# A dead write behind each gather on GpSimd, and the last groups' softmax amid the spreads in front

## The chip, the core and the metric

The kernel runs on one core of a Trainium2 chip. The metric is the device time of one execution, in microseconds (us). The engines that matter here are TensorE (PE: matmuls and transposes), VectorE (DVE: elementwise work and scans), ScalarE (ACT) and GpSimd (POOL), which in this kernel issues the indirect DMAs. Each engine works off its own list of instructions in order, and semaphores tie the lists together.

## What is computed

A graph attention layer and a mixture-of-experts layer, each on the layer-normalised rows and added to them. There are 3125 nodes of 256 features and 50,000 edges, sorted by target node, with 8 attention heads:

```
h = (x @ W).reshape(N, H, C)
a_src = einsum('nhc,hc->nh', h, att_src);  a_dst = einsum('nhc,hc->nh', h, att_dst)
e = leaky_relu(a_src[src] + a_dst[dst], 0.2)
e = exp(e - segment_max(e, dst)[dst])
alpha = e / (segment_sum(e, dst)[dst] + 1e-16)
out = segment_sum(h[src] * alpha, dst).mean over heads + bias
...
x = x + gat(layernorm(x));  x = x + moe(layernorm(x))      # 8 experts, top 2
```

## The kernel before

The aggregation is done ahead of the projection: for every node and head the alpha-weighted sum of the normalised source rows is built, and W is applied to these sums afterwards (L1217). The edges stand in 392 blocks of 128. Nine groups take them in turn: groups 0 to 6 have 48 blocks, group 7 has 32 and group 8 has 24. Four blocks make a quad, so a group has 12, 8 or 6 quads.

What each engine does for a group:

- GpSimd gathers. One indirect DMA for a block (L780, function `gather`) brings the source rows of its 128 edges, with their scores, into a ring of 96 slots, two groups' worth. From group 2 on each quad's gathers wait until TensorE has used up what stood in these slots. The DMAs have no other wait and follow one another; group 0's are issued in pieces, with 4 DMAs of another table (L870) behind the first 28.
- VectorE runs the softmax over sorted segments. `flags` marks where a target begins and ends; `scores` (L1786) adds the gathered source scores to the target scores, and so waits for the group's gathers and for TensorE's `near_scores` (semaphore `near_done`); `local_softmax` scans (L1799 onward) over pieces of 128 edges; `join_pieces` (L1825 to L1842) joins the pieces that share a target; `bound` reads registers; `divide` (L1818) and `weigh` (L1850 to L1858) make the alphas; `rescale` (L1875) corrects sums that were begun before. `near_hots(g + 1)` (L1608) prepares the next group's table of targets; `spreads` (L1888) writes for each quad the alphas at their targets' places, the weights of the matmul, into a ring of 8 quads.
- TensorE multiplies quad after quad (L1078) and, between quads, does the small matmuls that the next group's softmax needs. These are `near_scores` (L1087), the turn of the scores (L1094), the gathering of the pieces (L1099), the return of their factors (L1104, L1105) and the turn of the alphas (L1111). The tuple `steps` of a group says after which quad each of the last four stands: `(turn, pieces, factors, alphas)`. For group 6 it is (5, 8, 12, 12), and `near_scores` comes after the first quad; each of these steps waits for VectorE.

So while TensorE works on the quads of group g, VectorE writes its spreads and then runs the softmax of group g + 1, and GpSimd is gathering further ahead. Which of them is last sets the pace. After the last quad follow the projection, the router and the experts, which the change doesn't touch.

The order of VectorE's list is this loop:

```
for g in range(GROUPS):
    dve.wait_ge(near_done, g + 1)
    flags(g)                       # 6 also does 7's and 8's
    scores(g); local_softmax(g); join_pieces(g)
    at, cols = bound(g); divide(g); weigh(g); rescale(g, at, cols)
    near_hots(g + 1)
    dve.wait_ge(alphaT_done, g + 1)
    spreads(g)
```

Of the kernel before, what the change touches and what calls it, by code (L numbers as in the profile page):

```python
# [73 lines left out]
def gat_moe_kernel(nc, x, src, dst, W, att_src, att_dst, gnn_bias, router_w, w1, b1, w2, b2, out):  # L74
# [69 lines left out]
    with ExitStack() as ctx:  # L144
# [370 lines left out]
        def kb_of(g):  # L515
            return GROUP_PLAN[g][0]

        def chunks_of(g):
            return GROUP_PLAN[g][1]
# [7 lines left out]
        def got_of(g):  # L527

            return g % 2 if g < GROUPS - 2 else g - GROUPS + 4
# [200 lines left out]
        def _(pool):  # L730
# [41 lines left out]
            pool.sem_inc(consts_ready, 1)  # L772


            def gather(g, first, last):
                for s in range(first, last):
                    if g >= 2 and s % QUAD == 0:
                        pool.wait_ge(block_done, first_of[g] - ROOM + s + QUAD + 1)
                    b = first_of[g] + s
                    pool.indirect_dma_start(rows[:, slot_of(b), :], None, node_table,  # L780
                                            bass.IndirectOffsetOnAxis(idx[:, b:b + 1], 0)).then_inc(got[got_of(g)], 16)

            def gather_far_scores(g):
                pool.tensor_scalar(far_idx[:, 0:blocks_of(g)], dst_far[:, first_of[g]:first_of[g + 1]],
# [179 lines left out]
        def _(pe):  # L964
# [142 lines left out]
            def turn_alpha(g, kb, chunks):  # L1107
                pe.wait_ge(alpha_scan, g + 1)
                to = alpha_bank[:, 0:chunks * kb * H].rearrange("p (c k h) -> p k c h", k=kb, h=H)
                for k in range(kb):  # L1110
                    m = pe.transpose(to[:, k, :, :], buf_X[0:H * chunks, k * BLK:(k + 1) * BLK], ident[0:H * chunks, 0:H * chunks])  # L1111
                m.then_inc(alphaT_done, 1)

            def group(g, quad, slot, ring, size, nxt, steps):

                turn, pieces, factors, alphas = steps

                def softmax_step(done):
                    if done == min(turn, 1):
                        near_scores(g + 1, quad + size // QUAD, kb_of(nxt), chunks_of(nxt))  # L1120
                    if done == turn:
                        turn_scores(g + 1, kb_of(nxt))
                    if done == pieces:
                        gather_pieces(g + 1, chunks_of(nxt))
                    if done == factors:
                        return_pieces(g + 1)
                    if done == alphas:
                        turn_alpha(g + 1, kb_of(nxt), chunks_of(nxt))

                is_far = pe.value_load(far[0:1, bass.ds(g, 1)], min_val=0, max_val=2 * NS)  # L1130
                with pe.If(is_far < 1):
                    for q in range(size // QUAD):
# [22 lines left out]
                                .then_inc(block_done, 1)  # L1155
                        softmax_step(q + 1)
                with pe.Else():
                    before_g = pe.value_load(far_before[0:1, bass.ds(g, 1)], min_val=0, max_val=NB)
                    with pe.Fori(0, size // 2) as s:
                        for e in range(2):  # L1160
                            b = quad * QUAD + (2 * s + e)
                            at = pe.value_load(place[0:1, bass.ds(b, 1)], min_val=0, max_val=MAX_PLACE)
                            start = pe.value_load(home_of[0:1, bass.ds(b, 1)], min_val=0, max_val=NS - 1)
                            more = pe.value_load(extras[0:1, bass.ds(b, 1)], min_val=0, max_val=NS)
                            before = pe.value_load(extra_before[0:1, bass.ds(b, 1)], min_val=0, max_val=NB + NS)
                            in_ring = pe.snap((2 * s + (ring * QUAD + e)) % (SPREAD_RING * QUAD))
                            pe.wait_ge(rescaled, g + 1)
                            pe.wait_ge(far_rows_ready, before_g + 2 * s + (e + 1))
                            pe.wait_ge(acc_free, start + 1)
                            pe.wait_ge(spread_ready, quad + (s // (QUAD // 2)) + 1)  # L1170
                            add_block(at, far_rows[:, e, :], spread[:, bass.ds(in_ring, 1), :]).then_inc(block_done, 1)
                            with pe.If(more > 0):
                                with pe.Fori(0, more) as d:
                                    n = before + d
                                    pe.wait_ge(acc_free, start + d + 1)
                                    pe.wait_ge(extra_ready, n + 2)
                                    for k in range(2):
                                        pe.matmul(columns[:, k, bass.ds(((start + d) % ACC_RING) * 512, HOME * H)],
                                                  far_rows[:, e, k * P:(k + 1) * P], extra[:, bass.ds(n % 2, 1), :],
                                                  start=False, stop=True, skip_group_check=True)  # L1180
                                    pe.drain().then_inc(extra_done, 1)
                            pe.drain().then_inc(far_done, 1)
                    for done in sorted({n for n in (*steps, min(turn, 1)) if n}):
                        softmax_step(done)

            pe.wait_ge(near_ready, 1)
            near_scores(0, 0, GROUP_KB, CHUNKS)
# [5 lines left out]
            with pe.Fori(0, LOOPED // 2) as pair:  # L1193
                for j in range(2):
                    group(2 * pair + j, pair * (2 * per_group) + j * per_group, slot_of(j * GB), j * per_group % SPREAD_RING, GB, 0, (5, 9, 12, 12))
            steps_of = {WHOLE - 1: (5, 8, 12, 12), WHOLE: (2, 6, 8, 8), GROUPS - 1: (0, 0, 0, 0)}
            for g in range(LOOPED, GROUPS):
                if g == GROUPS - 1:
                    pe.drain().then_inc(whole_done, 1)
                group(g, first_of[g] // QUAD, slot_of(first_of[g]), first_of[g] // QUAD % SPREAD_RING, blocks_of(g), min(g + 1, GROUPS - 1),  # L1200
                      steps_of.get(g, (5, 9, 12, 12)))
            pe.wait_ge(in_proj_w, 16 * 2)
            pe.wait_ge(w_router_placed, 1)
            pe.wait_ge(consts_ready, 5)
# [263 lines left out]
        def _(dve):  # L1468
# [409 lines left out]
            def keep_alpha(g):  # L1878
                dve.tensor_copy(alpha[:, first_of[g]:first_of[g + 1], :], alphas_in_bank(g)).then_inc(alpha_ready, 1)

            def spreads(g):
                keep, first_mask, last_mask, hot, ends, inner = masks(g)
                for q in range(blocks_of(g) // QUAD):
                    quad = first_of[g] // QUAD + q
                    if quad >= SPREAD_RING:
                        dve.wait_ge(block_done, (quad - SPREAD_RING + 1) * QUAD + 1)
# [7 lines left out]
                        keep_alpha(g)  # L1894

            for g in range(GROUPS):
                dve.wait_ge(near_done, g + 1)
                if g < GROUPS - 2:
                    flags(g)
                if g == GROUPS - 3:  # L1900

                    flags(GROUPS - 2)
                    flags(GROUPS - 1)
                scores(g)
                local_softmax(g)
                join_pieces(g)
                at, cols = bound(g) if g else (0, ())
                divide(g)
                weigh(g)
                rescale(g, at, cols)  # L1910
                if g + 1 < GROUPS:
                    near_hots(g + 1)
                dve.wait_ge(alphaT_done, g + 1)
                spreads(g)


            def over_part(t):
# [352 lines left out]
```

## Time and profile before

| what | value |
|---|---|
| time, median of 3 runs | 951.34 us (951.01 to 954.57) |
| profiled execution | 959.34 us, of which the span is 957.6 us |
| mean granted TensorE clock in the profiled execution | 0.823 |
| PE busy | 699.7 us (73% of the span) |
| DVE busy | 640.8 us (67%) |
| POOL busy | 573.9 us (60%) |
| ACT busy | 363.9 us (38%) |

Times in rows are microseconds from the start of the span, unless marked ns. A bracket at the end of a row gives the idle time of the engine just before the instruction and what ended it; "issue" is idle time for which the profile shows no wait. An instruction's end can lie a little behind the start of the next on the same engine, since they overlap. The profiled execution is 8.0 us above the median of the runs.

### The profile page before, as it was taken

What the parts mean: (1) busy time and instruction counts of PE and PEld (TensorE: products, weight loads), DVE (VectorE), ACT (ScalarE), POOL (GpSimd) and SP (SyncE); (2) the same over time, 40 slices, a digit from 0 to 9 for tenths busy, and PEclk for the clock granted to TensorE, in tenths of its full rate; (3) what the DMA queues carried; (4) which work ended last, traced back from release to release, by engine and by line L of the source; (5) the groups of instructions that cost most, each with busy time, mean ns of one, the idle gap of its engine ahead of it and who ended that gap; (6) DMA issues with size and microseconds to landing.
All of it is one profiled execution on the core that took longest, in us unless ns stands there. A gap on an engine that the chain in (4) does not pass through costs nothing.

```text
span 957.6 us, 16359 instructions
## 1 busy us (share of the span) xinstructions
PE 699.7 (73%) x3876; PEld 632.7 (66%) x3877; DVE 640.8 (67%) x1829; ACT 363.9 (38%) x795; POOL 573.9 (60%) x613
## 2 busy tenths in 40 slices
PE   4988506376546764567656968699999998889894
PEld 3988406366436754467656958588888877668793
DVE  6727786376683765848678768547777788855562
ACT  3301203485545633333122210024344342867662
POOL 2077777777777777777777730134054153676786
PEclk9655555797778977877578879799999999999997
DMA  9736365887877857676565654199997865577763
GB/s 321 205 97 133 108 149 171 269 288 231 267 240 229 283 183 226 207 219 186 160 182 159 184 165 166 39 334 348 362 341 270 306 245 140 130 135 122 117 93 37
DMA packets 102473, 192.59 MB, mean 201 GB/s; under 512 B 22875, under 2 KB 61070, under 8 KB 101728
## 3 DMA queue, kind: packets, MB, share of 16 engines
q0 software_dynamic: 30176, 69.02, 30.2%
q1 hardware_dynamic: 57616, 80.31, 25.8%
q10 hardware_dynamic: 14576, 42.02, 11.5%
q8 instruction: 46, 0.75, 0.3%
q14 instruction: 59, 0.48, 0.2%
HBM read 129.20 MB, written 64.06 MB: 202 GB/s over the span
## 4 chain that ended last, share of the span: by engine, by line
PE 33%; DVE 19%; POOL 17%; DMA 15%; issue 11%; POOLq 1%; ACT 1%; DVEq 1%; ACTq 1%; SPq 0%; PEld 0%; PEldq 0%
POOL ring L780 15%; PE banks L1217 15%; PE banks L1078 9%; DMA out<-ring 8%; PE banks L1002 4%; DMA ring<-node_table,idx 4%; DVE banks L1496 2%; PE banks L1087 1%; DMA ring<-in_x 1%; PE banks L988 1%; DMA stretch_table<-score_table 1%; PE banks L1257 1%; POOL out L924 1%; PE banks L1094 1%; DVE arena L1818 1%
## 5 line engine op out<-in xcount | busy, mean ns | idle before, releaser
L780 POOL DMA_INDIRECT ring<-node_table,idx x392 | 387.1, 987 | 155.1 <-issue 111.5
L1078 PE MATMUL banks<-arena,ring 128*128 128x160 f32 x1568 | 265.4, 334 | 49.6 <-DVE arena L1888 31.4
L1078 PEld LDWEIGHTS banks<-arena,ring 128*128 128x128 f32 x1568 | 251.6, 217 | 61.1 <-issue 60.4
L1359 ACT COPY arena<-banks 128x400 f32<-128x400 f32 x200 | 88.5, 494 | 325.0 <-PE banks L1078 201.6
L1217 PE MATMUL banks<-ring 128*128 128x264 f32 x544 | 123.1, 387 | 0.0
L1217 PEld LDWEIGHTS banks<-ring 128*128 128x128 f32 x544 | 103.2, 190 | 17.2
L1888 DVE TENSOR_TENSOR arena<-hot,banks 128x640 f32<-128x640 f32 x84 | 64.7, 819 | 62.7 <-PE banks L1078 62.7
L924 POOL DMA_INDIRECT out<-ring x56 | 89.7, 1602 | 27.5 <-DMA out<-ring 17.6
L1257 PEld LDWEIGHTS banks<-ring 128*128 128x128 f32 x448 | 58.5, 197 | 22.2 <-ACT ring L1426 7.3
L1257 PE MATMUL banks<-ring 128*128 128x128 f32 x448 | 63.1, 286 | 12.3 <-issue 4.2
L1270 PE MATMUL banks<-arena,ring 128*128 x224 | 59.6, 389 | 1.9 <-DVE ring L2181 1.5
L1094 PE MATMUL banks<-ident,edge_e 128*128 128x128 f32 x25 | 7.1, 413 | 71.2 <-DVEq L1789 71.2
L1217 PE MATMUL banks<-ring,arena 128*128 128x264 f32 x256 | 58.4, 387 | 0.0
L1363 ACT COPY banks<-zeros 128x400 f32<-128x400 f32 x100 | 50.5, 505 | 10.6 <-ACT arena L1359 9.5
L1217 PEld LDWEIGHTS banks<-ring,arena 128*128 128x128 f32 x256 | 48.6, 190 | 8.1
L2181 DVE SCALAR_TENSOR_TENSOR ring<-banks,job_w,ring 128x256 f32<-128x256 f32 x56 | 27.1, 484 | 39.9 <-DMA out<-ring 24.6
L906 POOL COPY arena<-tags 128x3 f32<-128x3 f32 x21 | 3.9, 187 | 81.3 <-DVEq L2037 80.3
L1094 PEld LDWEIGHTS banks<-ident,edge_e 128*128 128x128 f32 x25 | 4.1, 201 | 72.8 <-DVEq L1789 72.8
L910 POOL DMA_INDIRECT slot_table<-arena,slots x42 | 44.2, 1053 | 12.7 <-issue 11.3
L1379 ACT COPY ring<-ring 128x448 f32<-128x448 f32 x30 | 29.0, 1015 | 55.7 <-DMA ring<-agg_table 46.0
L1365 ACT COPY banks<-zeros 128x400 f32<-128x400 f32 x100 | 49.8, 498 | 0.0
L891 POOL TENSOR_TENSOR ring<-ring,bias_bc 128x256 f32<-128x256 f32 x25 | 19.1, 797 | 40.8 <-DMA ring<-in_x 40.8
(421 smaller groups left out, 1110.8 us busy)
## 6 DMA issues: line engine op xcount, KB each, us to landing
agg_table<-arena ACTq DMA_DIRECT2D x100, 400.0 KB, 3.6
ring<-agg_table SPq DMA_DIRECT2D x25, 1600.0 KB, 10.1
ring<-slot_table SPq DMA_DIRECT2D x56, 130.0 KB, 2.4
ring<-node_table,idx POOLq DMA_INDIRECT x392, 2.9
near_hot<-dst_table SPq DMA_DIRECT2D x28, 192.0 KB, 6.9
ring<-in_x SPq DMA_DIRECT2D x8, 640.0 KB, 11.7
ring<-in_L_gnn_W SPq DMA_DIRECT2D x4, 1024.0 KB, 8.0
arena<-in_L_ffn_w SPq DMA_DIRECT2D x16, 256.0 KB, 8.6
```

What stands on the lines that cost most here:

```text
L780: pool.indirect_dma_start(rows[:, slot_of(b), :], None, node_table, bass.IndirectOffsetOnAxis(idx[:, b:b + 1], 0)).then_inc(got[got_of(g)] ...
L910: pool.indirect_dma_start(slot_table, bass.IndirectOffsetOnAxis(slots[:, k, t:t + 1], 0), tn[t % TN_RING], None).then_inc(sent[t % TN_RING ...
L924: pool.indirect_dma_start(out, bass.IndirectOffsetOnAxis(xs[j % XS_RING][:, D:D + 1].bitcast(I32), 0), ybuf[j % Y_RING], None, bounds_chec ...
L1002: m = pe.matmul(bank[score_bank(a, t)][:, t * n:(t + 1) * n], xT[:, t, k * P:(k + 1) * P], va[:, k, 0:H + NX] if a == 0 else va_of[1][:, k ...
L1078: m = pe.matmul(columns[:, k, bass.ds(at * (UNIT * H), SPREAD * H)], lhs[:, k * P:(k + 1) * P], weights, start=False, stop=True, skip_grou ...
L1217: m = pe.matmul(bank[proj_bank(t)][:, 0:CN], aggt[t % AGG_RING][:, k * H + h, :], W_sb[:, k, h, :], start=(k == 0 and h == 0), stop=(k == ...
L1257: m = pe.matmul(h_bank[j % 2][:, f * P:(f + 1) * P], w1_now[j % 2][:, k, f * P:(f + 1) * P], xsT[j % 2][:, k, :], start=(k == 0), stop=(k ...
L1270: m = pe.matmul(y_bank[j % 2][:, 0:D], h_sb[j % 2][:, f, :], w2_sb[:, bass.ds(e, 1), f, :].rearrange("p e n -> p (e n)"), start=(f == 0), ...
L1359: act.copy(stage[j][:, k * SLOTS * H:(k + 1) * SLOTS * H], views[k]).then_inc(drained, 1)
L1363: act.copy(views[0], zeros[:, 0:1].to_broadcast([P, SLOTS * H]))
L1365: act.copy(views[1], zeros[:, 0:1].to_broadcast([P, SLOTS * H])).then_inc(acc_free, 1)
L1888: dve.tensor_tensor(spread[:, s:s + QUAD, :].rearrange("p s (d h) -> p s d h", h=H), hot[:, q * QUAD:(q + 1) * QUAD, :].unsqueeze(3).to_br ...
```

## The change

There are three edits.

1. `gather` calls a new function `pause()` behind each of its DMAs. It waits for the semaphore `pool_chain` to reach the count given so far, and writes zeros to `job_i` (128 x 56 int32, a tile that is not read after the start), which raises `pool_chain` by one. So write n waits for the signal of write n-1. The gathers themselves get no new wait.
2. `near_hots(g + 1)` stands ahead of `weigh(g)`, for every group.
3. The last two groups' softmax moves. `scores(7)` and `local_softmax(7)` come after 8 of group 6's 12 spreads; the other 4 follow. `near_scores(8)` moves on TensorE from group 7's first quad to the turn of group 7's alphas, inside group 6, whose steps become (3, 7, 10, 11). In group 7 the rescaling stands behind 2 spreads; `scores(8)` comes after 4 spreads, `local_softmax(8)` after all 8.

The diff, without what concerns the branch for far edges, which this data does not take:

```diff
             pool.sem_inc(consts_ready, 1)
 
 
+            def pause():
+
+                pool.wait_ge(pool_chain, count[0])
+                count[0] += 1
+                pool.memset(job_i[:, :], 0).then_inc(pool_chain, 1)
+
             def gather(g, first, last):
...
                     pool.indirect_dma_start(rows[:, slot_of(b), :], None, node_table,
                                             bass.IndirectOffsetOnAxis(idx[:, b:b + 1], 0)).then_inc(got[got_of(g)], 16)
+                    pause()
...
-            def group(g, quad, slot, ring, size, nxt, steps):
+            def group(g, quad, slot, ring, size, nxt, steps, near_at=1, ahead_of_far=0):
...
                 def softmax_step(done):
-                    if done == min(turn, 1):
+                    if turn and done == near_at:
                         near_scores(g + 1, quad + size // QUAD, kb_of(nxt), chunks_of(nxt))
...
                     if done == alphas:
                         turn_alpha(g + 1, kb_of(nxt), chunks_of(nxt))
+                        if nxt == GROUPS - 2:
+                            near_scores(GROUPS - 1, first_of[GROUPS - 1] // QUAD, kb_of(GROUPS - 1), chunks_of(GROUPS - 1))
...
-            steps_of = {WHOLE - 1: (5, 8, 12, 12), WHOLE: (2, 6, 8, 8), GROUPS - 1: (0, 0, 0, 0)}
+            steps_of = {WHOLE - 1: (3, 7, 10, 11), WHOLE: (2, 6, 8, 8), GROUPS - 1: (0, 0, 0, 0)}
+            near_at = {WHOLE: None}
...
-            def spreads(g):
+            def spreads(g, first, last):
                 keep, first_mask, last_mask, hot, ends, inner = masks(g)
-                for q in range(blocks_of(g) // QUAD):
+                for q in range(first, last):
...
             for g in range(GROUPS):
-                dve.wait_ge(near_done, g + 1)
                 if g < GROUPS - 2:
+                    dve.wait_ge(near_done, g + 1)
                     flags(g)
-                if g == GROUPS - 3:
-
-                    flags(GROUPS - 2)
-                    flags(GROUPS - 1)
-                scores(g)
-                local_softmax(g)
+                    if g == GROUPS - 3:
+
+                        flags(GROUPS - 2)
+                        flags(GROUPS - 1)
+                    scores(g)
+                    local_softmax(g)
                 join_pieces(g)
                 at, cols = bound(g) if g else (0, ())
                 divide(g)
-                weigh(g)
-                rescale(g, at, cols)
                 if g + 1 < GROUPS:
                     near_hots(g + 1)
-                dve.wait_ge(alphaT_done, g + 1)
-                spreads(g)
+                weigh(g)
+                quads = blocks_of(g) // QUAD
+                if g < GROUPS - 2:
+                    rescale(g, at, cols)
+                    dve.wait_ge(alphaT_done, g + 1)
+                    if g < GROUPS - 3:
+                        spreads(g, 0, quads)
+                    else:
+                        spreads(g, 0, SPREAD_RING)
+                        dve.wait_ge(near_done, g + 2)
+                        scores(g + 1)
+                        local_softmax(g + 1)
+                        spreads(g, SPREAD_RING, quads)
+                elif g == GROUPS - 2:
+                    dve.wait_ge(alphaT_done, g + 1)
+                    spreads(g, 0, 2)
+                    rescale(g, at, cols)
+                    spreads(g, 2, 4)
+                    dve.wait_ge(near_done, g + 2)
+                    scores(g + 1)
+                    spreads(g, 4, quads)
+                    local_softmax(g + 1)
+                else:
+                    rescale(g, at, cols)
+                    dve.wait_ge(alphaT_done, g + 1)
+                    spreads(g, 0, quads)
```

GpSimd's list around group 0's gathers. `ring` takes the gathered rows, `job_i` is the dead tile. Before:

```order
L770 AFFINE_SELECT beyond<-row_ids 128x2
L780 DMA ring<-node_table,idx 128x264 x28
L870 DMA arena<-stretch_table,stretch_idx 98x160 x4
L780 DMA ring<-node_table,idx 128x264 x32
L803 TENSOR_LOAD far
```

After, around the same 4 DMAs:

```order
L786 DMA ring<-node_table,idx 128x264
L779 MEMSET job_i 128x56
L877 DMA arena<-stretch_table,stretch_idx 98x160 x4
L786 DMA ring<-node_table,idx 128x264
L779 MEMSET job_i 128x56
L786 DMA ring<-node_table,idx 128x264
L779 MEMSET job_i 128x56
```

A write now stands behind every gather, and every gather but the first of a run has a write in front of it; the 4 DMAs of the other table still follow one another.

VectorE's list from group 6's spreads to group 7's softmax. `hot` holds the targets, `edge_e` the scores. Before:

```order
L1608 TENSOR_TENSOR near_hot<-near_hot,near_key 128x1024
L1888 TENSOR_TENSOR arena<-hot,banks 128x640
L1879 COPY arena<-banks 128x384
L1888 TENSOR_TENSOR arena<-hot,banks 128x640 x11
L1786 TENSOR_TENSOR edge_e<-ring,banks 128x16x2x8
L1788 SCALAR_TENSOR_TENSOR edge_e<-edge_e 128x256
L1794 TENSOR_SCALAR arena<-arena 128x257
```

After, 8 spreads and group 7's scores stand ahead of these rows, which begin near the end of its local softmax:

```order
L1822 COPY ends<-arena 128x2
L1823 TENSOR_TENSOR ends<-ends,inner 128x1
L1824 TENSOR_TENSOR piece_in<-chunk_sel,ends 128x96
L1826 TENSOR_SCALAR arena<-arena 128x256
L1828 RECIPROCAL arena<-arena 128x128
L1904 TENSOR_TENSOR arena<-hot,banks 128x640 x4
L1841 COPY piece_all<-banks 8x3x2x16
```

Four spreads stand between the local softmax of group 7 and the joining of its pieces (L1841); before, all 12 stood ahead of its scores.

TensorE's list at the end of group 6. `piece_f` and `fac_diag` are the factors, `near_hot` the table of targets. Before, the three small steps stand together behind the last quad:

```order
L1078 MATMUL banks<-arena,ring 128x160
L1104 MATMUL banks<-piece_f,head_selT 128x33
L1105 MATMUL banks<-fac_diag,ones 128x8
L1111 MATMUL banks<-ident,arena 128x16x8 x2
L1131 UNCONDITIONAL_BRANCH
```

After, the factors stand behind the tenth quad, and the alphas' turn behind the eleventh, here with the last instruction of that quad and the first of the twelfth:

```order
L1085 MATMUL banks<-arena,ring 128x160
L1118 MATMUL banks<-ident,arena 128x16x8 x2
L1094 MATMUL banks<-arena,near_hot 128x32 x6
L1157 REGISTER_ALU x3
L1085 ISA
```

`near_scores(8)` (L1094 of the kernel after) follows the alphas' turn at once, with one more quad of group 6 behind it.

## Rows read from the trace of the kernel before

**Rows 1.** Costliest groups: busy us, mean ns, idle before it and the releaser.

```profile
L780 POOL DMA_INDIRECT ring<-node_table,idx x392 | 387.1, 987 | 155.1 <-issue 111.5
```

**Rows 2.** The gather line's own view: who waited for it, and its landing.

```profile
  DVE edge_e L1786: 35.4, 5
...
DMA to landing us min/median/max: 2.7/2.9/4.7
```

**Rows 3.** GpSimd's timeline, two gathers: start us, us, engine, line, operation, [idle before].

```profile
94.20 0.96 POOL L780 DMA_INDIRECT ring<-node_table,idx  x1 [0.30 <-issue]
...
561.20 0.95 POOL L780 DMA_INDIRECT ring<-node_table,idx  x1 [0.30 <-issue]
```

**Rows 4.** VectorE's timeline, scores of groups 5 and 6.

```profile
433.21 1.12 DVE L1786 TENSOR_TENSOR edge_e<-ring,banks 128x240 f32<-128x240 f32 x4 [7.76 <-DMA ring<-node_table,idx]
...
496.83 0.55 DVE L1786 TENSOR_TENSOR edge_e<-ring,banks 128x384 f32<-128x384 f32 x1
```

**Rows 5.** GpSimd's timeline, DMAs beside COPYs.

```profile
695.07 1.04 POOL L910 DMA_INDIRECT slot_table<-arena,slots  x1 [0.28 <-POOL arena L906]
...
780.53 0.80 POOL L902 DMA_DIRECT2D out<-ring  x1
781.32 0.20 POOL L895 COPY arena<-node_ids_i 128x1 int32<-128x1 int32 x1
781.44 0.30 POOL L895 COPY near_hot<-node_ids_i 128x1 int32<-128x1 int32 x2
781.67 0.78 POOL L902 DMA_DIRECT2D out<-ring  x1
```

**Rows 6.** GpSimd's timeline, the first two writes of zeros.

```profile
0.86 0.31 POOL L738 MEMSET ring<- 128x256 f32 x1 [0.29 <-POOLq L2260]
1.11 0.20 POOL L739 MEMSET ident<- 128x128 f32 x1
```

**Rows 7.** VectorE's timeline, from group 6's spreads to group 7's near table.

```profile
528.52 5.93 DVE L1888 TENSOR_TENSOR arena<-hot,banks 128x640 f32<-128x640 f32 x8
...
544.58 0.69 DVE L1799 TENSOR_TENSOR_SCAN arena<-arena,banks 128x256 f32<-128x256 f32 x1 [0.39 <-PE banks L1094]
...
553.56 0.26 DVE L1808 TENSOR_TENSOR piece_in<-chunk_sel,ends 128x96 f32<-128x96 f32 x1
...
555.05 0.25 DVE L1825 COPY piece_all<-banks 8x96 f32<-8x96 f32 x1
...
560.48 0.40 DVE L1842 TENSOR_SCALAR fac_diag<-ident,piece_f 8x8 f32<-8x8 f32 x1
562.64 0.95 DVE L1818 RECIPROCAL arena<-arena 128x128 f32<-128x128 f32 x1 [1.76 <-issue]
563.63 0.43 DVE L1819 TENSOR_TENSOR banks<-banks,arena 128x256 f32<-128x256 f32 x1
567.83 0.19 DVE L1850 TENSOR_TENSOR piece_out<-banks,chunk_sel 128x32 f32<-128x32 f32 x1 [3.76 <-PE banks L1105]
...
571.40 0.96 DVE L1608 TENSOR_TENSOR near_hot<-near_hot,near_key 128x768 f32<-128x768 int32 x1 [0.16 <-DVE banks L1875]
```

**Rows 8.** TensorE's timeline, groups 6 and 7.

```profile
528.76 4.63 PE L1078 MATMUL banks<-arena,ring 128*128 128x160 f32 x16 [2.82 <-DVE arena L1888]
533.18 2.30 PE L1087 MATMUL banks<-arena,near_hot 128*128 128x32 f32 x16
535.32 8.94 PE L1078 MATMUL banks<-arena,ring 128*128 128x160 f32 x64
...
570.26 0.44 PE L1111 MATMUL banks<-ident,arena 128*128 128x128 f32 x2 [2.54 <-DVE arena L1858]
573.71 4.63 PE L1078 MATMUL banks<-arena,ring 128*128 128x160 f32 x16 [3.01 <-DVE arena L1888]
578.14 1.57 PE L1087 MATMUL banks<-arena,near_hot 128*128 128x32 f32 x12
...
581.80 0.38 PE L1094 MATMUL banks<-ident,edge_e 128*128 128x128 f32 x2
```

More of the change, by code:

```diff
@@ L1157, in group @@
                 with pe.Else():
+                    far_steps = sorted({n for n in (*steps, near_at) if turn and n})
+                    for done in far_steps:
+                        if done <= ahead_of_far:
+                            softmax_step(done)
                     before_g = pe.value_load(far_before[0:1, bass.ds(g, 1)], min_val=0, max_val=NB)
@@ L1182, in group @@
                             pe.drain().then_inc(far_done, 1)
-                    for done in sorted({n for n in (*steps, min(turn, 1)) if n}):
-                        softmax_step(done)
+                    for done in far_steps:
+                        if done > ahead_of_far:
+                            softmax_step(done)
             pe.wait_ge(near_ready, 1)
@@ L1195, in _ @@
                     group(2 * pair + j, pair * (2 * per_group) + j * per_group, slot_of(j * GB), j * per_group % SPREAD_RING, GB, 0, (5, 9, 12, 12))
-            steps_of = {WHOLE - 1: (5, 8, 12, 12), WHOLE: (2, 6, 8, 8), GROUPS - 1: (0, 0, 0, 0)}
+            steps_of = {WHOLE - 1: (3, 7, 10, 11), WHOLE: (2, 6, 8, 8), GROUPS - 1: (0, 0, 0, 0)}
+            near_at = {WHOLE: None}
+            ahead_of_far = {WHOLE - 1: 7}
             for g in range(LOOPED, GROUPS):
@@ L1200, in _ @@
                 group(g, first_of[g] // QUAD, slot_of(first_of[g]), first_of[g] // QUAD % SPREAD_RING, blocks_of(g), min(g + 1, GROUPS - 1),
-                      steps_of.get(g, (5, 9, 12, 12)))
+                      steps_of.get(g, (5, 9, 12, 12)), near_at.get(g, 1), ahead_of_far.get(g, 0))
             pe.wait_ge(in_proj_w, 16 * 2)
```

## The prediction

> **What bounds the kernel now.** I read the page's costliest groups first. GpSimd's 392 gathers (L780) keep it busy 387.1 us, with 155.1 us of idle time in front of them, 111.5 us of it "issue", a wait for nothing that the profile shows [rows 1]. Then I asked that line's own view who waits for it: VectorE's score additions (L1786), 35.4 us in 5 waits. The same answer says that a gather lands 2.9 us after its issue, by the median [rows 2]. Third, GpSimd's timeline: each gather takes 0.95 to 0.96 us and starts 0.30 us after the end of the one before, so one comes every 1.25 us from the first of these rows to the last gather of all [rows 3]. A group of 48 blocks thus takes 60 us of GpSimd, which does nothing else in that stretch. Fourth, VectorE's timeline: group 5's scores start at 433.21 us after 7.76 us of idle time that a gather ends; group 6's, at 496.83, show no wait of that kind [rows 4]. So up to group 5 the gathers' spacing sets the pace, and from group 6 to the last quad the ring of VectorE and TensorE does: softmax, spreads, matmuls.
>
> **The write behind each gather: 392 new instructions on GpSimd.** Their own width is not in the trace, since no 128x56 write stands there. A 128x256 write takes 0.31 us and a 128x128 one 0.20 [rows 6], that is 0.86 ns a column, so 56 columns are worked out to 0.20 − 72 × 0.00086 = 0.14 us. The first two lie 0.25 us apart though the first lasts 0.31, so 0.06 us overlap, and a following instruction would see 0.08 us. What decides is whether these 0.08 to 0.14 us come on top of the 0.30 us gap, lie inside it, or take its place. Three neighbours in the trace bear on it [rows 5]:
> - A COPY behind a DMA starts at the DMA's end: 780.53 + 0.80 = 781.33, the COPY at 781.32. So the gap is no rest that the engine owes after a DMA.
> - A DMA behind plain COPYs starts by the time these end: three COPYs stand between 781.33 and 781.67, and no gap is left. From DMA to DMA that is 0.34 us, though, hardly less than the usual 0.30 and with more work inside.
> - A DMA that must wait for a COPY's result starts 0.28 us after it and takes 1.04 us: GpSimd needs 0.28 us ahead of a DMA when nothing overlaps that time.
>
> The simplest reading of the three is that the 0.28 to 0.30 us are preparation of the next DMA, which runs beside a plain write but not beside another DMA. Then the write sits inside the gap and the spacing stays 1.25 us: cost 0. The bounds: if the gap is peculiar to DMA behind DMA and the write replaces it, each gather gains 0.30 − 0.08 = 0.22 us (0.18 with a little idle time left over); if the preparation starts only when the write is done, each loses 0.08, at most 0.14. I take 0, because the one direct sighting, 0.34 us with 0.34 us of copying inside, is nearest to it, and keep −0.22 and +0.14 for the range.
>
> What the page "GPSIMD Engine Reference" of the Trainium skill says (section 2.1, Instruction dispatch) speaks against the change: each core of GpSimd takes the next instruction as soon as its own share of the one before is finished, out of one queue. By that rule alone, as the Trainium skill has it, the write's share would stand in front of every gather's preparation, and the time would be that of the second rival, 970 instead of 949; the trace agrees in that the 0.34 us at 781.67 are no shorter than a bare gap, and no run here shows a gather behind a write.
>
> **The added wait.** Write n waits for the signal of write n−1. That was given a gather earlier, 1.25 us before, so the wait finds it there: 0. Behind it on GpSimd stands gather n+1, and for the last gather of a group VectorE's scores wait, so a late signal would cost directly; nothing in the rows makes it late.
>
> **The moved softmax.** near_hots(g+1), 0.96 us in the last case and longer for bigger groups, goes ahead of the weights on VectorE. It stood behind the rescaling and ahead of the spreads [rows 7], on the same engine and in the same chain: moved, not saved, cost 0. For group 7 the order changes more. Before: all 12 spreads of group 6 go out, then the scores, and the scan starts at 544.58 [rows 7]. After: 8 spreads, scores once the near scores are there (533.18 + 2.30 = 535.5 [rows 8]), then TensorE turns them after its third quad. That quad ends at 528.76 + 4.63 + 2.30 + 2 × 2.23 = 540.2 (2.23 being a quarter of the 8.94 us that 4 quads take), less the overlap in these ends, so some 539.9. The scan then starts at about 540.4 instead of 544.58, 4.2 us earlier. From scan to pieces took 544.58 to 553.82, 9.24 us, so they are ready at 549.6. Two more operations reach to 550.9 (555.05 − 553.82 = 1.23), and the last 4 spreads (0.74 each, 5.93 over 8) to 553.8. These used to run beside TensorE, and now hold back the join, which needs 5.83 (555.05 to 560.88): the factors come at 559.7, about 1 us earlier than before, not 4.
>
> TensorE has done 7 quads by 539.9 + 4 × 2.23 = 548.8, waits for the pieces to about 550, and ends its tenth quad at about 556.7; it waits 3 us for the factors at its new step 10. VectorE, which no longer waits for TensorE there (3.76 us at 567.83 now), needs 1.76 idle for register loads, 0.95 + 0.43 for the division, 0.96 for near_hots and 2.43 for the weights (567.83 to 570.26, where TensorE takes them): alpha is ready at 566.2 instead of 570.26 [rows 7, 8]. TensorE turns it (0.44), does the near scores of group 8 that it used to do inside group 7 (1.57), and the twelfth quad (2.23 as in a running row of quads, 4.63 as the first one behind a wait), which ends at 570.4 to 572.8. With 1.4 us allowed for the group's start, as long as from the near table's end to the first matmul now (571.40 + 0.96 to 573.71), group 7's first quad begins between 571.8 and 574.2; the row has 573.71 [rows 8]. Two quads later, now without the 1.57 between them, group 8's scores are turned: 578.8 to 581.2 instead of 581.80. From there to the last quad the chain is the old one. Gain 0.6 to 3.0, and I take 2. If the last 4 spreads starve TensorE for longer than worked out, up to 1 us is lost instead.
>
> **Sum.** 0 for the writes, 0 for the wait, 0 for near_hots, −2 for the tail. The profiled execution took 959.34 us (span 957.6), so it would be 957.3. It lies 8.0 us above the median of 951.34; carried over to that, **949.3 us**. A likeliest case's own range is 946 to 952.
>
> **Rivals.**
> 1. *The gap goes (faster).* A plain instruction between two DMAs takes away the 0.30 us, as behind the COPYs at 781.67. Groups 0 to 5 have 288 gathers, 28 of them ahead of the stretches' DMAs, where GpSimd waits for other data anyway; 260 are left. With 0.18 us each, those 260 bring 47 us by group 5's scores, more than all 35.4. So all 35.4 of waits go and no more: VectorE's and TensorE's ring then sets the pace, at about 60 − 35.4 / 5 = 53 us a group against GpSimd's 48 × 1.07 = 51. 951.3 − 35.4 − 2 = **914**. For it: the trace shows no gap where a plain instruction precedes. Against it: it has no case in which DMA to DMA across such an instruction is shorter than 0.30. Half that saving would give 951.3 − 260 × 0.09 − 2 = 926, and 0.03 us a gather still 942.
> 2. *The write comes on top (slower).* Where the next gather's preparation begins only at the write's end, each gather costs 0.08 more. Place: GpSimd's row of gathers, ahead of group 5's scores, whose wait of 7.76 us says that every microsecond there counts. 260 × 0.08 = 20.8, so 951.3 + 20.8 − 2 = **970**. With 0.14 it is 36, or 985. It decides from about 0.03 us a gather: 260 × 0.03 − 2 = 6. Group 7's scores, taken earlier now, would wait for gathers too: the gather before the last 24 starts at 561.20 − 24 × 1.25 = 531.2 and lands by 534.1, only 1.4 ahead of 535.5, which adds up to 4 us. For it: a linked COPY ahead of a DMA did cost 0.28 and a longer DMA. Against it: the DMA at 781.67 shows no gap.
> 3. *The moved softmax does nothing or harm* while the writes are hidden: the four held-back spreads empty TensorE's queue ahead of quad 9, and group 7's alpha comes no earlier: 951 to 953. It is inside the forecast's neighbourhood and no case of its own for the sign.
>
> **Chances.** A measurement of this kernel can tell about 0.5% (4.8 us) from no change. The forecast (gap hides the write) has 0.38, with 0.06 of it faster than 946.6, 0.29 within, 0.03 above 956.1. The gap that goes has 0.36, all of it faster. The write on top has 0.26, with 0.03 too small to tell and 0.23 slower. Together: faster 0.42, same 0.32, slower 0.26. The range has to reach both neighbours: down to 911 (all waits gone and the tail's whole 5), up to 972 (a little past the +0.08 case, since 0.14 is the far bound).
>
> **What would show it.** In the changed kernel's GpSimd timeline: the distance from one gather's start to the next. 1.25 is the forecast, 1.03 to 1.10 the first rival, 1.33 the second; and whether a gather's own 0.95 us changed. On VectorE: the 5 waits for gathers at L1802, still about 35 us, or near 0, or near 55. In the tail: the scan of group 7 near 540.4 while group 6's row of spreads starts at 528.52 as now, TensorE's wait for the factors after its tenth quad near 3 us, and the turn of group 8's scores 0.6 to 3.0 earlier. The forecast is wrong if the spacing moves by over 0.03 us, wrong in the tail only if the spacing stays and the time moves by more than 5 us.

## The result, and the profile after

The changed kernel takes 966.2 us (median of 7 runs, 964.51 to 969.53) against 951.2 us for the kernel before (8 runs). The ratio is 1.0154, with a 95% interval from 1.0129 to 1.0178: some 15 us slower. The forecast was 949.3, so the sign was wrong. The measured time lies inside the range, near the second rival, "the write comes on top".

| what | before | after |
|---|---|---|
| span of the profiled execution | 957.6 us | 967.5 us |
| first gather behind the 4 other DMAs, to the first projection matmul | 92.9 to 623.9: 531.0 us | 92.9 to 629.3: 536.4 us |
| from there to the end | 333.7 us | 338.2 us |
| GpSimd busy | 573.9 us | 637.5 us |
| VectorE's waits for gathers | 35.4 us, 5 times | 28.1 us, 5 times |

The two profiled executions differ by 10 us, while the medians differ by 15: the profile of before was itself 8 us above its median, that of after 3 above. What the change costs is therefore read from ratios of several runs, and the profiles are read for where things stand. Nearer to the median is the profile of the last experiment below, 951.19 us with a ratio of 0.9997: from the same gather to the first projection matmul it shows 523.8 us, and 334.7 behind. Against that profile the changed kernel is 12.6 us longer in the first part and 3.5 in the second.

The groups of the page after, with the columns of [rows 1]:

```profile
L786 POOL DMA_INDIRECT ring<-node_table,idx x392 | 387.6, 989 | 102.7 <-issue 63.3
...
L779 POOL MEMSET job_i<- 128x56 int32 x392 | 64.4, 164 | 0.2
```

The gathers are as long as before. The writes take 164 ns each and start without a gap, and the gathers' idle time fell by 52 us, 12 us less than the 64 us that the writes take. These 12 us lengthen GpSimd's row of gathers. Its timeline shows how, at an inner pair and at the border between groups 2 and 3 (start, length, idle before):

```profile
242.87 0.95 POOL L786 DMA_INDIRECT ring<-node_table,idx  x1 [0.16 <-issue]
243.81 0.16 POOL L779 MEMSET job_i<- 128x56 int32 x1
244.14 0.95 POOL L786 DMA_INDIRECT ring<-node_table,idx  x1 [0.16 <-issue]
245.08 0.17 POOL L779 MEMSET job_i<- 128x56 int32 x1
246.00 1.05 POOL L786 DMA_INDIRECT ring<-node_table,idx  x1 [0.75 <-issue]
```

Where [rows 3] had 0.30 us between two gathers, there is now a write of 0.16 and a gap of 0.16, 0.32 in all. Over the whole row the median distance from start to start is 1.275 us instead of 1.251. At the border it is 246.00 − 244.14 = 1.86 us. The row of before has 1.25 there, as at every border between its groups:

```profile
240.96 0.95 POOL L780 DMA_INDIRECT ring<-node_table,idx  x1 [0.30 <-issue]
242.21 0.95 POOL L780 DMA_INDIRECT ring<-node_table,idx  x1 [0.30 <-issue]
```

What stands at a border is a register load and a branch on the far edges. In the kernel before, GpSimd's list came to the first of these (the load of L803, behind gather 60) at 117.8 us, when the DMA then running was the 48th: it worked 12 gathers ahead. After, the same load comes at 132.8, when the write behind the 59th gather has just ended (132.59 + 0.17): one gather ahead. The later borders are alike, 12 gathers ahead before and 1 after.

```profile
L803 POOLq TENSOR_LOAD <-far x1: 503/503/503, 117.8 to 117.8; - x1
```

```profile
L810 POOLq TENSOR_LOAD <-far x1: 502/502/502, 132.8 to 132.8; - x1
```

(These are two lines' own views, before and after: durations in ns, first and last start in us.) The signal that follows that load releases group 0's scores on VectorE, and these now wait for it. VectorE's timeline before, at groups 0, 1 and 7:

```profile
122.99 0.55 DVE L1786 TENSOR_TENSOR edge_e<-ring,banks 128x384 f32<-128x384 f32 x1
...
186.93 1.12 DVE L1786 TENSOR_TENSOR edge_e<-ring,banks 128x240 f32<-128x240 f32 x4 [8.00 <-DMA ring<-node_table,idx]
...
542.86 0.41 DVE L1786 TENSOR_TENSOR edge_e<-ring,banks 128x256 f32<-128x256 f32 x1
```

And after, at groups 0, 1, 5, 6 and 7:

```profile
134.32 0.56 DVE L1802 TENSOR_TENSOR edge_e<-ring,banks 128x384 f32<-128x384 f32 x1 [12.94 <-POOLq L813]
...
189.66 1.12 DVE L1802 TENSOR_TENSOR edge_e<-ring,banks 128x240 f32<-128x240 f32 x4
...
441.01 1.12 DVE L1802 TENSOR_TENSOR edge_e<-ring,banks 128x240 f32<-128x240 f32 x4 [8.96 <-DMA ring<-node_table,idx]
...
501.49 0.56 DVE L1802 TENSOR_TENSOR edge_e<-ring,banks 128x384 f32<-128x384 f32 x1 [0.93 <-DMA ring<-node_table,idx]
...
544.82 0.42 DVE L1802 TENSOR_TENSOR edge_e<-ring,banks 128x256 f32<-128x256 f32 x1 [6.09 <-DMA ring<-node_table,idx]
```

Three things are to be seen. Group 0 is 11.3 us late, but group 1 only 2.7, and its wait of 8.00 us for gathers is gone: that delay ran into a wait that was there anyway. Group 5 is 7.8 us late and still waits for gathers [rows 4]. And group 7's scores, which did not wait for gathers before, now wait 6.09 us for them, with 4 spreads held behind.

### The profile page after: what moved, and what is told of

The parts are those of the page before. It is cut to its first block, busy times and chain, and to the rows that moved or that the text cites. A ratio compares the mean times of both kernels' runs of the same rounds, so it can differ in the third digit from the quotient of the medians.

```text
span 967.5 us, 16751 instructions
## 1 busy us (share of the span) xinstructions
PE 697.1 (72%) x3876; PEld 628.9 (65%) x3877; DVE 643.8 (67%) x1829; ACT 363.6 (38%) x795; POOL 637.5 (66%) x1005
## 4 chain that ended last, share of the span: by engine, by line
PE 31%; POOL 20%; DVE 20%; DMA 13%; issue 9%; ACT 2%; POOLq 1%; DVEq 1%; ACTq 1%; SPq 0%; PEld 0%; PEldq 0%
POOL ring L786 16%; PE banks L1233 15%; PE banks L1085 9%; DMA out<-ring 7%; POOL job_i L779 3%; DMA ring<-node_table,idx 3%; PE banks L1009 2%; DVE banks L1512 2%; PE banks L1094 1%; DMA agg_table<-arena 1%; DMA ring<-in_x 1%; PE banks L1273 1%; PE banks L995 1%; PE banks L1286 1%; DVE near_hot L1624 1%
## 5 line engine op out<-in xcount | busy, mean ns | idle before, releaser
L779 POOL MEMSET job_i<- 128x56 int32 x392 | 64.4, 164 | 0.2
L1286 PE MATMUL banks<-arena,ring 128*128 x224 | 61.8, 400 | 3.7 <-DVE ring L2219 2.6
L917 POOL DMA_INDIRECT slot_table<-arena,slots x42 | 44.2, 1051 | 12.7 <-issue 11.3
```

The source lines that it names most:

```text
L779: pool.memset(job_i[:, :], 0).then_inc(pool_chain, 1)
L917: pool.indirect_dma_start(slot_table, bass.IndirectOffsetOnAxis(slots[:, k, t:t + 1], 0), tn[t % TN_RING], None).then_inc(sent[t % TN_RING ...
L1286: m = pe.matmul(y_bank[j % 2][:, 0:D], h_sb[j % 2][:, f, :], w2_sb[:, bass.ds(e, 1), f, :].rearrange("p e n -> p (e n)"), start=(f == 0), ...
```

## Experiments

Each runs beside the kernel before on one chip; ratios are to those runs. "Spacing" is the median distance from gather to gather. "Row" is the time from the first gather behind the 4 other DMAs to the last gather of group 5, in the run's profile: 334.0 us in the kernel before.

**The two halves, and how far back a write waits.** Writes alone, on the kernel before:

```diff
+            def pause():
+                pool.wait_ge(pool_chain, count[0])
+                count[0] += 1
+                pool.memset(job_i[:, :], 0).then_inc(pool_chain, 1)
...
+                    pause()
```

> The kernel before with the write and its wait behind each gather, and none of the moves. Theory 1 (the gathers' row): the changed kernel's gathers come every 1.275 us instead of 1.25, and at each group's border 0.4 to 0.7 us more stand between two gathers, since GpSimd no longer works ahead of its DMAs; 260 x 0.025 + 5 x 0.5 = 9 us by group 5's scores. Expects 958 to 964, gathers spaced 1.275, group 0's scores held to about 134 us by the far-score signal behind gather 60. Theory 2 (the moves): the order of the last two groups is what costs. Expects no more than 954 here.

Measured: 964.23 us against 953.4, ratio 1.0104 (1.0076 to 1.0132). Spacing 1.275, most borders between groups at 1.61 to 2.39 us, row 341.8.

The moves alone are the changed kernel with `pause` and its call taken out.

> The changed kernel without the writes and their waits: the moves alone. Theory 1 expects 950 to 953, gathers spaced 1.25, group 0's scores at 123 us. Theory 2 expects 956 or more, with TensorE waiting about 2 us behind group 7's first quad for the rescaling and group 8's scores turned later than in the kernel before.

Measured: 952.28 us, ratio 0.9987 (0.9966 to 1.0008). Spacing 1.251, row 333.1. TensorE does wait 1.95 us behind group 7's first quad, but the whole is no slower. VectorE's and TensorE's timelines, at group 7's scores and at that quad's successor:

```profile
531.27 0.42 DVE L1795 TENSOR_TENSOR edge_e<-ring,banks 128x256 f32<-128x256 f32 x1 [4.45 <-DMA ring<-node_table,idx]
```

```profile
566.25 6.28 PE L1078 MATMUL banks<-arena,ring 128*128 128x160 f32 x32 [1.95 <-DVEq L1885]
```

Here too the scores wait for gathers, but these come as early as in the kernel before. Theory 2 falls: the order by itself doesn't cost. Yet 1.04% and −0.13% make 0.9%, and both together were 1.54%.

Narrow writes, 8 slices of the dead tile by turns:

```diff
+            wrote = [0]
+            def pause():
+                at = wrote[0] % 8 * 7
+                pool.wait_ge(pool_chain, count[0] - min(wrote[0], 7))
+                wrote[0] += 1
+                count[0] += 1
+                pool.memset(job_i[:, at:at + 7], 0).then_inc(pool_chain, 1)
```

> The kernel before with a write of 7 columns behind each gather, in 8 slices of the dead tile by turns, write n waiting for write n-8 (the first eight for what stood before them). If it is the wait for the write just before that keeps GpSimd from working ahead, the borders between groups (0.4 to 0.7 us in the changed kernel) and the late signal to group 0 (134 us) go back to what they were (no border gap, 123 us), and only the write's own share of the spacing is left: 951 to 957. If the write itself does it, all is as in the run with writes of 56 columns.

Measured: 955.07 us, ratio 1.0003 (0.9986 to 1.0021). Spacing 1.257, every border 1.26, row 334.7. The hold, a wait that keeps GpSimd's list from running ahead, no longer shows at the borders, and 392 writes cost nothing that can be measured. It is loosened, not gone: the list runs 6 gathers ahead here, not 12, and group 0's signal comes at 125.4 us instead of 118.8. At an inner pair:

```profile
237.54 0.95 POOL L789 DMA_INDIRECT ring<-node_table,idx  x1 [0.19 <-issue]
238.50 0.12 POOL L782 MEMSET job_i<- 128x7 int32 x1
238.80 0.95 POOL L789 DMA_INDIRECT ring<-node_table,idx  x1 [0.18 <-issue]
```

A write of 0.12 and a gap of 0.18 are again the 0.30 us of the bare row: a short write does lie inside the gap.

The same narrow writes, each waiting for the one just before (`count[0]` in place of `count[0] - min(wrote[0], 7)`):

> The same writes of 7 columns in 8 slices, write n waiting for write n-1. Told apart from the run that waits 8 back by the distance alone: if the distance decides, this is 958 to 964 like the writes of 56 columns, with the border gaps and the signal at 134 us. If the write's width decides, it is nearer to 951.

Measured: 957.35 us, ratio 1.0035 (1.0005 to 1.0064). Spacing 1.257 again, but borders of 1.59 to 2.56, row 339.9. The border between groups 2 and 3 in its timeline:

```profile
239.69 0.95 POOL L789 DMA_INDIRECT ring<-node_table,idx  x1 [0.18 <-issue]
240.63 0.13 POOL L782 MEMSET job_i<- 128x7 int32 x1
241.92 0.95 POOL L789 DMA_INDIRECT ring<-node_table,idx  x1 [1.17 <-issue]
```

So the distance alone brings the gaps at the borders and about 3 us, by the interval 0.5 to 6; it does not bring the 10 us of the wide writes. The time lies just under the 958 to 964 expected if the distance decides: distance and width both matter.

**Why halves that cost 0.9% cost 1.5% together.** First the changed kernel again, with three relatives.

> The changed kernel once more, beside the three that follow. So far the writes alone cost 1.0% and the moves alone gain 0.1%, yet both together cost 1.5%. Theory A (they meet): moved ahead, group 7's scores wait for their gathers (6.1 us in the changed kernel, 4.4 with the moves alone, none with the writes alone), so the gathers' delay, which the old order hides from there on, passes to the end. It expects 964 to 967 again. Theory B (chance): the part behind the aggregation, 338 us in the changed kernel's profile against 334 to 336 in the others, was long by accident; it expects about 961 to 963 and a part of 334.

Measured: 969.61 us against 954.72, ratio 1.0129 (1.0098 to 1.016). The time is above the 964 to 967 expected, but so is that of the kernel before beside it; the ratio agrees with the first measurement. The part behind the aggregation was again long, 336.9 us; what it means stays open, see below.

> The changed kernel with narrow writes of 7 columns in 8 slices, write n waiting for write n-8. Theory A: the row of gathers is then that of the kernel before but for 0.006 us a gather, 2 us in all, so the moves keep their gain and the time is 951 to 954. Theory B of another cause (moves and writes disturb each other in some other way, on GpSimd's memory accesses or by the number of instructions): 958 or more.

The edit is the loose narrow `pause` above, put into the changed kernel. Measured: 957.04 us, ratio 1.0019 (0.9997 to 1.004). That lies between the two theories (951 to 954, and 958 or more). It is 0.32% above the moves without writes, at the edge of what the two intervals can tell apart. Group 7's scores, which wait for gathers in both runs, start 442.3 us behind the row's first gather here and 440.0 there, so the gathers' small delay is passed on. Whether that is the whole of the 0.32% these runs don't show.

> The changed kernel with group 6's order as it was: all 12 spreads ahead of group 7's scores, and TensorE's steps (5, 8, 12, 12); the writes and the moves of group 7 and 8 stay. Theory A: group 7's scores no longer wait for gathers, and the time is that of the writes alone, 961 to 964. If it is the order inside group 7 (rescaling behind 2 spreads, for which TensorE waits 1.95 us) that costs, it stays at 966.

```diff
-            steps_of = {WHOLE - 1: (3, 7, 10, 11), ...
+            steps_of = {WHOLE - 1: (5, 8, 12, 12), ...
...
-                        spreads(g, 0, SPREAD_RING)
+                        spreads(g, 0, quads)
                         dve.wait_ge(near_done, g + 2)
                         scores(g + 1)
                         local_softmax(g + 1)
-                        spreads(g, SPREAD_RING, quads)
```

Measured: 964.1 us, ratio 1.0095 (1.0066 to 1.0125), that of the writes alone. The interval overlaps with that of the changed kernel beside it; the runs themselves are 963.02 to 968.49 here and 965.08 to 971.96 there. VectorE's timeline of this run around group 7's scores:

```profile
545.50 0.82 DVE L1904 TENSOR_TENSOR arena<-hot,banks 128x640 f32<-128x640 f32 x1 [1.35 <-PE banks L1085]
546.24 0.41 DVE L1802 TENSOR_TENSOR edge_e<-ring,banks 128x256 f32<-128x256 f32 x1
```

The scores start at 546.24, without a wait, and all 12 spreads are behind them. In the changed kernel they start at 544.82, after 6.09 us of waiting, with 4 spreads still to do. TensorE's timelines show what the new order gains and pays, in us:

| profile | group 6's first quad to the turn of group 7's alphas | from there to the first projection matmul |
|---|---|---|
| moves alone | 36.8 | 56.5 |
| changed kernel | 38.8 | 56.7 |
| group 6's order undone | 41.7 | 53.1 |

The new order pays 3.4 to 3.6 us behind the alphas' turn, where the twelfth quad now stands, whether the gathers are late or not. It gains 4.9 us ahead of that turn when they are in time, and 2.9 when they are late. So the late gathers take some 2 us of what the order gains. The repeat of the changed kernel has 39.1 and 60.1, but at a mean granted TensorE clock of 0.79 in this stretch, where the three above have 0.83 to 0.85; its 60.1 is not used.

> No writes; the moves, with 10 of group 6's 12 spreads ahead of group 7's scores instead of 8. With 8, VectorE waits 4.4 us for group 7's gathers while 4 spreads stand behind it. Two more spreads fit that wait (0.74 us each, as TensorE frees their places every 2.2 us), so the join comes 1.5 us earlier: 949 to 952, 0.5 to 1.5 below the moves alone. If the wait for TensorE's places takes longer than the gathers, no gain: 951 to 953.

The edit is `SPREAD_RING + 2` for `SPREAD_RING` in both calls of `spreads`, without writes. Measured: 953.91 us, ratio 0.9993 (0.997 to 1.0016). The tenth spread waits 3.11 us for TensorE's place, and the scores start at 533.07, behind it: one wait for another, and no gain beside the moves alone, the other case that the expectation named.

```profile
523.30 5.93 DVE L1897 TENSOR_TENSOR arena<-hot,banks 128x640 f32<-128x640 f32 x8
532.34 0.82 DVE L1897 TENSOR_TENSOR arena<-hot,banks 128x640 f32<-128x640 f32 x1 [3.11 <-PE banks L1078]
533.07 0.41 DVE L1795 TENSOR_TENSOR edge_e<-ring,banks 128x256 f32<-128x256 f32 x1
```

**Width against hold.** Writes of 56 columns, by turns into two tiles that nobody reads any more:

```diff
+            def pause():
+                to = (job_i, home_at_i)[wrote[0] % 2]
+                pool.wait_ge(pool_chain, count[0] - min(wrote[0], 1))
+                wrote[0] += 1
+                count[0] += 1
+                pool.memset(to[:, 0:JOBS], 0).then_inc(pool_chain, 1)
```

> The kernel before with writes of 56 columns behind the gathers, by turns into the dead tile and into another that is not read any more, write n waiting for write n-2. It parts the width from the hold on GpSimd's list. If the write's width alone adds 0.024 us to each gather, the spacing is 1.275 as in the changed kernel, 260 x 0.024 = 6 us by group 5's scores, so 957 to 960 beside 954. If one write more of working ahead is enough, the group borders show 1.27 to 1.3 us instead of 1.6 to 2.4.

Measured: 962.68 us against 954.56, ratio 1.009 (1.0066 to 1.0115). Spacing 1.275, borders 1.27 to 1.28, row 338.8. One write more of freedom takes the border gaps away, and the time hardly falls beside the writes that wait 1 back. With writes of 56 columns the width is the larger part. The time is above the 957 to 960 expected, which counted the gathers only up to group 5. In other runs group 6's scores wait for gathers too (0.93 us in the changed kernel, 2.03 with the writes alone); in this run's profile they don't, so why it is above is not shown.

> The kernel before with a write of 100 columns behind each gather, write n waiting for write n-1. Writes of 7 and of 56 columns gave spacings of 1.257 and 1.275. If a write longer than some 0.13 us pushes the next gather back by what it is longer (0.84 ns a column less what overlaps), the spacing is 1.29 to 1.32 and the time 966 to 974. If 1.275 is the whole of it (a write's start, whatever its width), 960 to 965.

The edit is `home_at_i[:, :]` (128 x 100) for `job_i[:, :]` in the writes alone. Measured: 975.26 us, ratio 1.0229 (1.0197 to 1.0261), spacing 1.313, within the 1.29 to 1.32 expected; the time is just above the 966 to 974.

```profile
299.83 0.95 POOL L785 DMA_INDIRECT ring<-node_table,idx  x1 [0.17 <-PE banks L1084]
300.79 0.20 POOL L778 MEMSET home_at_i<- 128x100 int32 x1
301.15 0.95 POOL L785 DMA_INDIRECT ring<-node_table,idx  x1 [0.17 <-issue]
```

The gap behind the write stays at 0.17 us while the write grows from 0.16 to 0.20. So in these runs a gather starts 0.30 us behind the end of the one before, or 0.165 behind the write's end, whichever is later: 0.12 + 0.165 = 0.29 hides, 0.16 + 0.165 = 0.32 and 0.20 + 0.165 = 0.37 do not.

> The kernel before with only the wait behind each gather, for a signal given at the start, so that it always finds it; no write. If it is the wait as such that costs, spacing or borders change; if it is that write n-1 is not yet done when the list comes to write n, all is as before: spacing 1.251, borders 1.25, 952 to 955.

```diff
+            def pause():
+                pool.wait_ge(pool_chain, count[0])
```

Measured: 953.03 us, ratio 0.9997 (0.9979 to 1.0016), spacing 1.251, borders 1.25. A wait that finds its signal costs nothing that can be measured; what holds the list is that write n−1 has not run when the list comes to write n.

## Why the prediction was wrong

**The sum, from the runs.** 336 − 28 = 308 gathers stand ahead of group 6's scores and behind the 4 other DMAs. If every microsecond there counts, the writes' width gives 308 × (1.275 − 1.251) = 7.4 us; measured with the list nearly free, 0.9% or 8.6. For 100 columns it is 308 × 0.062 = 19.1, and with some 3 us of borders 22; measured 2.3%, 21.9. For 7 columns it is 308 × 0.006 = 1.8; measured 0.0% without the hold. The hold adds 0.33 us or more at each border; over the six of this stretch that is 4.3 us in the profile of the narrow writes and 3.2 in that of the wide ones. In time it is 3 us with the narrow writes (1.0035 against 1.0003) and no more than can be told with the wide ones (1.0104 against 1.009). Group 6's new order adds the rest: 1.0154 and 1.0129 with it against 1.0095 without it, 3 to 6 us. Of that, the profiles show some 2 us as lost to late gathers; where the others come from is not shown. That the writes slow VectorE itself is not seen: it is busy for 363.3 us before and 363.9 after in the stage up to the first projection matmul.

**Step by step.**
- *The write lies inside the gap: cost 0.* The mechanism is right for a short write and the size was off for this one. It takes 0.158 us at the median, not 0.14, and the gap has room for 0.30 − 0.165 = 0.135, not 0.30. I had read the 0.34 us between two DMAs with three COPYs inside [rows 5] as room for 0.30 us of work. It was no sighting of a gather behind a write: the DMA there is of another kind, and it started even before the COPYs' recorded end (781.67, against 781.44 + 0.30), where a gather starts 0.165 us behind the write's. 0.024 us were left outside, just under the 0.03 from which I let the second rival decide. By the Trainium skill's "GPSIMD Engine Reference" (section 2.1, Instruction dispatch), each core takes the next instruction when its share of the last is done. The trace agrees for the writes of 56 and 100 columns, behind which a gather starts 0.165 us after the write's end; those of 7 columns (0.12 us) add nothing to the 0.30 us gap.
- *The added wait: 0, since write n−1 was a gather earlier.* Wrong, and wrong in kind. I asked when the wait would be met on the engine. I should have asked when the list comes to it. Before, GpSimd's list ran 12 gathers ahead of the running DMA; with a wait for the write of one gather ago it was 1 ahead, for two ago 2. What I named as queued behind it was the next gather; what was really behind it were the register loads, branches and signals at the borders. The wait without a write (0.9997) and the narrow writes at either distance (1.0003 and 1.0035) show that the wait's distance is the cause. It is the smaller part, about 3 us.
- *The late signal to group 0* was not in the prediction at all. It moved group 0 by 11.3 us, and group 1's wait for gathers took up all but 2.7 of it.
- *near_hots: 0.* Not tried alone. The moves alone, which hold it, are at 0.9987.
- *The moved softmax: −2 us.* As a term alone it is within what the moves alone measured: −0.13% is −1.3 us, interval −3.2 to +0.8, which holds the forecast's −2 and the third rival's nothing alike. Beside the wide writes, group 6's part of it became a loss of 3 to 6. The path was not the one worked out. I had TensorE's third quad set the scan's start; with the moves alone the scores wait 4.45 us for group 7's gathers first, and the scan comes then. I had put this wait ("group 7's scores, taken earlier now, would wait for gathers too") only into the second rival, at up to 4 us, though the row of before left it 1.4 us of room at best. That room came from the median landing of 2.9 us [rows 2], and the gather that scores wait for can land later: group 5's last one starts at 426.98 and its scores at 433.21 in the kernel before, 6.2 us on, and 3.8 pass at group 7 with the moves alone (527.50 to 531.27). The last step of the working was also half a microsecond off: from group 7's first quad to the turn of group 8's scores, 581.80 − 573.71 − 1.57 leaves 6.5 us, where 7.0 was added.
- *The rivals.* The first, that the gap goes, is out: no run has a median spacing under 1.251. The second is what happened, at less a gather than I priced (0.024 instead of 0.08) and with two terms that I had at nothing or as an afterthought. Its sign on VectorE did not come: the waits for gathers are 28.1 us, not near 55, as part of the delay shows as group 0's wait of 12.9 for its signal. It had 0.26.
- The general error: two estimates of nothing, for the write and for its wait, lay on the one row that set the pace. 308 gathers turn 0.024 us into 7.

**What stays open.** The part behind the aggregation takes 338.2 and 336.9 us in the two profiles of the changed kernel, 333.7 before, and 333.9 to 336.8 in the other runs. Up to 3 us of the loss may thus lie where no instruction was changed. The five profiles with group 6's new order have 334.7 to 338.2 there, the eight with the old one 333.7 to 335.6; one profile a run doesn't tell whether that is chance. Nor do the runs show whether a delay of group 0's signal costs anything of its own.

## What to carry to other kernels

A filler instruction between two DMAs of one engine is free only up to the room that the DMA's own start leaves, and this room is measured, not read from the idle time: here 0.135 us of 0.30. A wait that is always met in time can still cost, if the engine's list used to run far ahead of its work: look for signals, branches and register loads that stand behind it. Before work is moved forward to an earlier place, look whether what it waits for is there by then, and what stands behind it in the same list while it waits.

## What the runs showed of the chip

- GpSimd's list ran 12 gathers ahead of the running DMA at every border, and with a write behind each gather and waits 8 back, 6: in both cases 12 instructions of the engine. With a wait for the write of one gather ago, the register load and branch at a border between groups showed as 0.33 to 1.3 us more than the usual distance; with a wait for two writes ago these gaps were gone, though a signal behind 60 gathers was still at 132.7 us instead of 118.8.
- In the profiles' rows a write behind a gather starts without a gap, and the next gather 0.30 us behind the gather's end or 0.165 us behind the write's, whichever is later (7, 56 and 100 columns: 1.257, 1.275 and 1.313 us from gather to gather). With a write behind it a gather itself takes 0.952 us instead of 0.946, and that is all that the narrow writes add.
